# Normalised rows of all four layer norms written by ScalarE, with a second order of the steps

**Profile.** One profiled execution on the slowest core, in us unless ns is written; L12 is line 12 of the kernel. 1 busy time (PEld: TensorE's weight loads), 2 busy tenths in 40 slices (PEclk: granted clock), 3 DMA queues, 4 the chain that ended last, 5 costly groups with the idle time before them and its releaser, 6 DMA issues.

```text
span 832.9 us, 28218 instructions
## 1 busy us (share of the span) xinstructions
PE 729.0 (88%) x13019; PEld 556.3 (67%) x13019; DVE 518.1 (62%) x1081; ACT 360.7 (43%) x593; POOL 52.2 (6%) x107
## 2 busy tenths in 40 slices
PE   4877778999899998999899998999899998978695
PEld 3754556677757776677667776687667775656575
DVE  5656646856667657856677656955776756844430
ACT  3333233554344533663344543662454444622252
POOL 1010000000110011000100011000100011000100
PEclk9986989999999999999999999999999999989998
DMA  7000000000000000000000000000000000000000
GB/s 231 3 14 1 2 17 4 0 2 3 4 2 26 3 4 3 26 1 4 4 1 26 3 5 2 26 2 4 4 0 26 4 3 3 13 2 2 2 13 14
DMA packets 13494, 10.54 MB, mean 13 GB/s; under 512 B 752, under 2 KB 12096, under 8 KB 13376
## 3 DMA queue, kind: packets, MB, share of 16 engines
q1 hardware_dynamic: 13376, 8.74, 3.5%
HBM read 6.64 MB, written 2.10 MB: 10 GB/s over the span
## 4 chain that ended last, share of the span: by engine, by line
PE 58%; DVE 28%; ACT 5%; issue 3%; POOL 2%; SPq 1%; DMA 1%; DVEq 0%; ACTq 0%; POOLq 0%
PE bank L1194 4%; PE bank L1205 4%; PE bank L1198 3%; PE bank L1195 3%; PE bank L947 3%; PE quad L1052 3%; PE bank L1175 2%; PE bank L1011 2%; DVE shared L643 2%; DVE q_amax L633 2%; PE bank L964 2%; DVE rope_c L799 2%; POOL ln_rs L433 2%; PE quad L1023 2%; PE bank L1132 2%
## 5 line engine op out<-in xcount | busy, mean ns | idle before, releaser
L1194 PE MATMUL bank<-hid_f,hh_T 128*128 128x512 f32 x256 | 109.2, 426 | 0.0
L1195 PE MATMUL bank<-hid_f,hh_T 128*128 128x512 f32 x256 | 100.8, 394 | 0.0
L1198 PE MATMUL bank<-hid_f,hh_T 128*128 128x512 f32 x256 | 100.5, 392 | 0.0
L786 DVE TENSOR_REDUCE max_w<-quad 128x16 f32<-128x1536 f32 x32 | 56.2, 1757 | 42.7 <-PE quad L1065 42.7
L1194 PEld LDWEIGHTS bank<-hid_f,hh_T 128*128 128x128 f32 x256 | 48.4, 189 | 11.9 <-issue 0.2
L1198 PEld LDWEIGHTS bank<-hid_f,hh_T 128*128 128x128 f32 x256 | 48.2, 188 | 11.0
L1195 PEld LDWEIGHTS bank<-hid_f,hh_T 128*128 128x128 f32 x256 | 48.4, 189 | 8.5
L431 POOL TENSOR_TENSOR ln_ve<-ln_mv,eps 128x4 f32<-128x4 f32 (+1 forms) x40 | 8.0, 199 | 734.5 <-DVE ln_mv L692 734.5
L825 DVE TENSOR_TENSOR hid_f<-shared,hid_f 128x512 fp32r<-128x512 f32 x64 | 42.8, 687 | 11.3 <-ACT hid_f L567 10.0
L590 ACT ACTIVATE hid_q<-bank,s_cols 128x512 f32<-128x512 f32 x16 | 11.0, 688 | 79.5 <-PE bank L1198 79.5
L558 ACT ACTIVATE hh_nat<-quad 128x1920 f32<-128x1920 f32 x16 | 28.4, 1772 | 36.2 <-PE quad L1111 36.2
(11 more groups left out here) (223 smaller groups left out, 1658.4 us busy)
## 6 DMA issues: line engine op xcount, KB each, us to landing
x_in<-in_L_attn_X_dram SPq DMA_DIRECT2D x8, 256.0 KB, 2.8
hh_nat<-in_L_ffn_h_w_dram SPq DMA_DIRECT2D x2, 1024.0 KB
out_dram<-x_out SPq DMA_DIRECT2D x8, 256.0 KB, 2.4
shared_w<-in_L_ffn_w_w_dram SPq DMA_DIRECT2D x2, 256.0 KB
cst<-in_consts_dram SPq DMA_DIRECT2D x1, 436.0 KB, 3.3
x<-in_L_ffn_w_w_dram SPq DMA_DIRECT2D x1, 256.0 KB
yT_w<-in_L_attn_w_attn_dram SPq DMA_DIRECT2D x1, 192.0 KB, 2.6
shared_w<-in_L_ffn_w_down_dram SPq DMA_DIRECT2D x1, 176.0 KB, 2.6
```

What stands on the lines that cost most here:

```text
L786: dve.tensor_reduce(max_w[:, t, :, :], by_head(quad).rearrange("p r m k n -> p r m (k n)"), AX.X, ALU.max, negate=True).then_inc(v["max"], 1)
L1194: pe.matmul(ps, w[:, 0, k, :], x[:, 0, k, :], start=(k == 0), stop=False)
L1195: pe.matmul(ps, w[:, 1, k, :], x[:, 0, k, :], start=False, stop=False)
L1198: last = pe.matmul(ps, w[:, 0, k, :], x[:, 1, k, :], start=False, stop=(k == NK - 1))
```

**Starting point.**

| | before |
|---|---|
| time, median of 3 runs | 834.71 us (833.15 to 836.97) |
| profiled execution: its time / its span | 834.63 us / 832.9 us |
| PE (TensorE) busy | 729.0 us (88%) |
| DVE (VectorE) busy | 518.1 us (62%) |
| ACT (ScalarE) busy | 360.7 us (43%) |
| POOL (GpSimd) busy | 52.2 us (6%) |
| chain that ended last, by engine | PE 58%, DVE 28%, ACT 5%, issue 3%, POOL 2% |
| one turn in mid-kernel, first c_gate matmul to the next one | 331.75 to 424.65 us of the span |

**Task.**

```python
def _layernorm(x, axis=-1, eps=1e-05):
    m = jnp.mean(x, axis=axis, keepdims=True)
    v = jnp.var(x, axis=axis, keepdims=True)
    return (x - m) / jnp.sqrt(v + eps)

x = L0_attn_X                                          # (8, 512, 128) float32
x = _layernorm(x + _L0_attn_ref(x, Wq, Wk, Wv, Wc, Ltri))   # linear attention, 16 heads of 8
x = _layernorm(x + _L0_ffn_ref(x, w_gate, w_up, w_down))    # fp4-quantised inputs, 352 wide
x = _layernorm(x + _L1_attn_ref(x, w_attn, w_proj))         # softmax over a window of 64 keys
x = _layernorm(x + _L1_ffn_ref(x, w1, w2, h1, h2, w3))      # 128 -> 512 -> 512 -> 512 -> 128, gelu
```

**Patch.** GpSimd makes a bias, minus the mean times 1/sqrt(variance + eps), for all four norms, in two instructions that follow the power. ScalarE writes all normalised rows; VectorE writes none. In ORDER, the step that writes the rows of norm 1 (a_normed2) stands ahead of the turn that reads them; the last steps of the second attention's first half (b_out 0, b_norm 0, b_weigh 2) go to the next turn, behind a_turnq; d_normed moves one turn ahead; parts of the second feed-forward are moved as well. The wait of TensorE for the prologue's weight copies goes from a_gate to a_turnq.

```diff
-        ln_bias = sb("ln_bias", [P, NT])
+        ln_bias = [sb(f"ln_bias{k}", [P, NT]) for k in range(4)]
...
         ORDER = [
-            (0, "a_turnq"), (-1, "b_normed", 0), (-1, "b_out", 1), (0, "a_gate", 0), (-1, "f_quad", 0), (0, "a_up", 0),
-            (-1, "b_norm", 1), (-1, "f_ffn", 1), (0, "a_gate", 1), (-1, "b_normed", 1), (0, "a_up", 1), (-1, "c_turn"),
-            (0, "a_gate", 2), (0, "a_up", 2), (-1, "c_gate", 0), (0, "a_gate", 3), (-1, "c_gate", 1), (0, "a_up", 3),
-            (-1, "c_gate", 2), (-1, "c_gate", 3), (-1, "f_quad", 1), (-1, "c_hidden", 1, 0, 0), (0, "a_quanth", 0, 0),
-            (-1, "c_hidden", 1, 0, 1), (0, "a_quanth", 0, 1), (-2, "d_normed"), (-1, "c_hidden", 1, 1, 0),
-            (-1, "c_hidden", 1, 1, 1), (-1, "c_hidden", 1, 2, 0), (0, "a_turnh", 0), (0, "a_quanth", 1, 0),
-            (-1, "f_quad", 2), (0, "a_quanth", 1, 1), (-1, "c_hidden", 1, 2, 1), (-1, "c_hidden", 1, 3, 0),
-            (-1, "c_hidden", 1, 3, 1), (-1, "c_hidden", 2, 0, 0), (0, "a_turnh", 1), (-1, "c_hidden", 2, 0, 1),
-            (0, "a_down"), (1, "a_turn"), (-1, "c_hidden", 2, 1, 0), (1, "a_proj", 0), (-1, "c_hidden", 2, 1, 1),
-            (0, "a_norm2"), (0, "b_turn"), (1, "a_proj", 1), (0, "a_normed2"), (0, "b_proj"), (0, "b_values", 0),
-            (-1, "d_hidden", 2, 2, 0), (0, "b_values", 1), (1, "a_scores", 0), (1, "a_scores", 1), (0, "b_turnqk"),
-            (1, "a_scores", 2), (1, "a_scores", 3), (0, "b_max", 0), (1, "a_state", 0), (-1, "d_hidden", 2, 2, 1),
-            (0, "b_max", 1), (1, "a_state", 1), (-1, "d_hidden", 2, 3, 0), (0, "b_max", 2), (1, "a_values", 0),
-            (-1, "d_hidden", 2, 3, 1), (1, "a_values", 1), (0, "b_max", 3), (0, "b_split"), (-1, "d_out", 0),
-            (-1, "d_out", 1), (1, "a_y", 0), (1, "a_y", 1), (-1, "d_out", 2), (-1, "d_out", 3), (-1, "d_norm"),
-            (1, "a_y", 2), (1, "a_y", 3), (0, "b_turnm"), (1, "a_norm"), (0, "b_score", 0), (0, "f_ffn", 0),
-            (0, "b_score", 1), (0, "b_weigh", 0), (0, "b_score", 2), (1, "a_normed"), (0, "b_weigh", 1), (1, "a_quant"),
-            (0, "b_out", 0), (0, "b_norm", 0), (0, "b_weigh", 2),
+            (0, "a_turnq"), (-1, "b_out", 0), (-1, "b_norm", 0), (-1, "f_ffn", 1), (-1, "b_weigh", 2), (-1, "b_normed", 0),
+            (0, "a_gate", 0), (-1, "b_out", 1), (0, "a_up", 0), (-1, "b_norm", 1), (-1, "f_quad", 0), (0, "a_gate", 1),
+            (-1, "b_normed", 1), (0, "a_up", 1), (-1, "c_turn"), (0, "a_gate", 2), (-1, "c_gate", 0), (0, "a_up", 2),
+            (-1, "c_gate", 1), (-1, "c_gate", 2), (-1, "c_gate", 3), (0, "a_gate", 3), (0, "a_up", 3), (-1, "f_quad", 1),
+            (-1, "c_hidden", 1, 0, 0), (0, "a_quanth", 0, 0), (-1, "c_hidden", 1, 0, 1), (0, "a_quanth", 0, 1),
+            (-1, "c_hidden", 1, 1, 0), (-1, "c_hidden", 1, 1, 1), (-1, "c_hidden", 1, 2, 0), (0, "a_turnh", 0),
+            (0, "a_quanth", 1, 0), (-1, "c_hidden", 1, 2, 1), (0, "a_quanth", 1, 1), (-1, "c_hidden", 1, 3, 0),
+            (-1, "c_hidden", 1, 3, 1), (-1, "f_quad", 2), (-1, "c_hidden", 2, 0, 0), (0, "a_turnh", 1),
+            (-1, "c_hidden", 2, 0, 1), (0, "a_down"), (-1, "c_hidden", 2, 1, 0), (1, "a_turn"), (0, "a_norm2"),
+            (0, "a_normed2"), (-1, "c_hidden", 2, 1, 1), (1, "a_proj", 0), (-1, "d_hidden", 2, 2, 0), (0, "b_turn"),
+            (1, "a_proj", 1), (0, "b_proj"), (0, "b_values", 0), (-1, "d_hidden", 2, 2, 1), (0, "b_values", 1),
+            (1, "a_scores", 0), (1, "a_scores", 1), (0, "b_turnqk"), (1, "a_scores", 2), (1, "a_scores", 3),
+            (0, "b_max", 0), (1, "a_state", 0), (-1, "d_hidden", 2, 3, 0), (0, "b_max", 1), (1, "a_state", 1),
+            (-1, "d_hidden", 2, 3, 1), (1, "a_values", 0), (0, "b_max", 2), (-1, "d_out", 0), (1, "a_values", 1),
+            (0, "b_max", 3), (-1, "d_out", 1), (0, "b_split"), (1, "a_y", 0), (1, "a_y", 1), (-1, "d_out", 2),
+            (-1, "d_out", 3), (-1, "d_norm"), (1, "a_y", 2), (1, "a_y", 3), (0, "b_turnm"), (1, "a_norm"),
+            (0, "b_score", 0), (1, "a_normed"), (0, "f_ffn", 0), (1, "a_quant"), (0, "b_score", 1), (0, "b_weigh", 0),
+            (-1, "d_normed"), (0, "b_score", 2), (0, "b_weigh", 1),
         ]
...
                 nc.gpsimd.tensor_tensor(ln_ve[:, k, tiles], ln_mv[k][:, tiles, 1], eps[:, tiles], ALU.add).then_inc(l_var[k], 1)
                 pool.wait_ge(l_var[k], n + 1)
                 nc.gpsimd.tensor_tensor(ln_rs[k][:, tiles], ln_ve[:, k, tiles], minus_half[:, tiles], ALU.pow).then_inc(l_rstd[k], 1)
-
-            def d_normed(i):
-
-                pool.wait_ge(l_rstd[3], i + 1)
-                nc.gpsimd.tensor_tensor(ln_bias[:, :], ln_mv[3][:, :, 0], minus_one[:, :], ALU.mult).then_inc(g_negated, 1)
-                pool.wait_ge(g_negated, i + 1)
-                nc.gpsimd.tensor_tensor(ln_bias[:, :], ln_bias[:, :], ln_rs[3][:, :], ALU.mult).then_inc(g_bias, 1)
+                nc.gpsimd.tensor_tensor(ln_bias[k][:, tiles], ln_mv[k][:, tiles, 0], minus_one[:, tiles], ALU.mult).then_inc(l_negated[k], 1)
+                pool.wait_ge(l_rstd[k], n + 1)
+                pool.wait_ge(l_negated[k], n + 1)
+                nc.gpsimd.tensor_tensor(ln_bias[k][:, tiles], ln_bias[k][:, tiles], ln_rs[k][:, tiles], ALU.mult).then_inc(l_bias[k], 1)
...
-            def d_normed(i):
-                act.wait_ge(g_bias, i + 1)
-                for t in range(NT):
-                    last = act.activation(x_out[:, t, :], ln_r[3][:, t, :], ACT.Identity, bias=ln_bias[:, t:t + 1],
-                                          scale=ln_rs[3][:, t:t + 1])
-                last.then_inc(l_step[3], 1)
-
+            def norm_rows(i, k, dst, part=0):
+                tiles = norm_tiles(k, part)
+                act.wait_ge(l_bias[k], NORM_PARTS[k] * i + part + 1)
+                for t in range(tiles.start, tiles.stop):
+                    last = act.activation(dst[:, t, :], ln_r[k][:, t, :], ACT.Identity, bias=ln_bias[k][:, t:t + 1],
+                                          scale=ln_rs[k][:, t:t + 1])
+                last.then_inc(l_step[k], 1)
+
...
+            STEPS = {"d_normed": lambda i: norm_rows(i, 3, x_out), "a_normed": lambda j: norm_rows(j, 0, x1),
...
-            def norm_rows(i, k, dst, part=0):
-
-                n, tiles = NORM_PARTS[k] * i + part, norm_tiles(k, part)
-                dve.wait_ge(l_step[k], 4 * n + 3)
-                dve.wait_ge(l_rstd[k], n + 1)
-                for t in range(tiles.start, tiles.stop):
-                    last = dve.tensor_scalar(dst[:, t, :], ln_r[k][:, t, :], ln_mv[k][:, t, 0:1], ln_rs[k][:, t:t + 1],
-                                             ALU.subtract, ALU.mult)
-                last.then_inc(l_step[k], 1)
-
...
             def a_turnq(j):
                 pe.wait_ge(v["qx"], 10 * (j + 1))
-                turn(ffn_bank(j, TURNQ_BANK), lambda t: xq[:, t, :], p["xqT"])
-
-            def a_gate(j, t):
-                if j == 0 and t == 0:
+                if j == 0:
                     pe.wait_ge(w_act, (len(turns) + 1) // 2)
                     pe.wait_ge(w_dve, len(turns) // 2)
                     pe.wait_ge(w_lo, len(lows))
+                turn(ffn_bank(j, TURNQ_BANK), lambda t: xq[:, t, :], p["xqT"])
+
+            def a_gate(j, t):
                 if t == 0:
                     pe.wait_ge(a["xqT"], j + 1)
                     since(pe, l_step[2], 8 * j - 7)
```

More of the change, by code:

```diff
@@ L229, in build @@
             "sta", "sca", "qx", "hid4", "qh", "rope", "kxw", "max", "split", "rden", "yw", "xlo", "h0", "lo1", "lo2")}
-        g_negated = sem("g_negated")
-        g_bias = sem("g_bias")
+        l_negated = [sem(f"l_negated{k}") for k in range(4)]
+        l_bias = [sem(f"l_bias{k}") for k in range(4)]
         vx_zero = sem("vx_zero")
@@ L447, in _ @@
             STEPS = {"a_weights": a_weights, "a_norm": lambda j: rstd(j, 0), "b_norm": lambda i, half: rstd(i, 2, half), "a_norm2": lambda j: rstd(j, 1),
-                     "d_norm": lambda i: rstd(i, 3), "d_normed": d_normed}
+                     "d_norm": lambda i: rstd(i, 3)}
             pool.wait_ge(zeroed, 2)
@@ L597, in a_weights @@
                 turn_copies(g, g + 1)
-            def d_normed(i):
-                act.wait_ge(g_bias, i + 1)
-                for t in range(NT):
-                    last = act.activation(x_out[:, t, :], ln_r[3][:, t, :], ACT.Identity, bias=ln_bias[:, t:t + 1],
-                                          scale=ln_rs[3][:, t:t + 1])
-                last.then_inc(l_step[3], 1)
-            STEPS = {"d_normed": d_normed, "a_weights": a_weights, "a_turn": a_turn, "a_proj": a_proj, "a_values": a_values, "a_y": a_y, "a_turnq": a_turnq, "a_gate": a_gate, "a_turnh": a_turnh,
+            def norm_rows(i, k, dst, part=0):
[6 more added lines that the diff above has]
+            STEPS = {"d_normed": lambda i: norm_rows(i, 3, x_out), "a_normed": lambda j: norm_rows(j, 0, x1),
```

(13 more changed lines are left out.)

**Outcome.** New time over old: 1.0273, so slower.

| | before | after |
|---|---|---|
| time, median | 833.97 us (4 runs, 833.15 to 836.97) | 856.42 us (4 runs, 855.01 to 858.46) |
| ratio, 95% interval | 1 | 1.0273 (1.0246 to 1.0299): slower |
| profiled execution: span | 832.9 us | 855.2 us |
| DVE busy / ACT busy / POOL busy | 518.1 / 360.7 / 52.2 us | 491.9 / 397.0 / 63.2 us |

The kernel became 2.7% slower, 22.4 us. VectorE was relieved of 26 us of work, and the kernel did not get faster by it. The same turn as ahead of the prediction ran from 339.42 to 435.75 us, 96.3 us instead of 92.9; over the first six whole turns the mean is 2.5 us longer. Of the 22.3 us between the two spans, these six turns make 15.0, the last whole turn 2.9, what stands ahead of them 2.8 and what follows 1.5.

What follows compares the result with a forecast made beforehand. TensorE was taken to set the pace, so the time from a norm's power to its rows counts. 1.55 - 0.35 - 0.5 = 0.7 us a turn, over eight turns 5.6 us, gave 840 us, range 826 to 852 us.

Steps and rivals of the forecast that it cites:

- how much longer a norm takes: From a norm's power to its rows: a whole norm about 0.9 us longer, a half about 0.65 us.
- where it counts: Norm 0 and the second half of norm 2 lie on the path, together adding 1.55 us a turn.
- VectorE's freed time: VectorE's 3.5 us less work a turn, from row writes taken away, shortens nothing.
- the gains from the order: Per turn, 0.35 us off the wait for ScalarE's copy, 0.5 us off that for the second quantisation.
- that the moves of the second feed-forward are free: Matmuls moved ahead of b_turn fill the longer wait for norm 1; no cost of moving them was counted.
- that norm 1 costs nothing: At b_turn, second feed-forward matmuls now ahead of it fill the longer wait for norm 1: 0 us.
- 8 equal turns: Whole kernel: a loss of 0.7 us a turn, taken over eight turns as 5.6 us.

Runs made afterwards that it cites:

- only the later part of the order: Kernel before, rows on VectorE, with the new order only from a_down to the projection of norm 0: 839.83 us, ratio 1.0043.
- the old order with rows on ScalarE: Kernel before's order, all rows on ScalarE; rows of norm 1 moved ahead of b_turn, those of norm 0 behind the first exponential: 869.53 us, ratio 1.0415.

**Why the prediction was wrong.**

The prediction was 840 us, 826 to 852; the kernel took 856.42 us. It forecast a loss of 0.7 us a turn, 5.6 us; the loss was 22.4 us.

The main cause of the loss is the longer way from the power on GpSimd to the written rows. With the whole new order kept and the rows of norms 0 to 2 given back to VectorE, the time was 839.47 us, 0.54% above the kernel before instead of 2.73%. That makes 17.9 us for the rows, where 12.4 us were forecast (8 x 1.55), and 4.5 us for the order, where a gain of 6.8 us was forecast (8 x 0.85).

**Right: how much longer a norm takes.** Forecast were 0.9 us for a whole norm and 0.65 us for a half, from two more GpSimd instructions and slower rows. Measured, from power to rows: 1.22 us became 2.19 us for norm 0 (0.96 more), 0.70 us became 1.41 us for half of norm 2 (0.71 more). Four rows on ScalarE take 1.65 us, 482 ns for one, on VectorE 1.12 us. The Trainium skill, "ScalarE: Activation LUTs", section "ACT is a hardware spline evaluator", under "What ACT_TABLE_LOAD costs", gives 280 ns + 0.833 ns an element for a 128-row instruction with its bias from memory, about 93 ns for each such operand, and 93 ns of overlap between neighbours. An estimate by it is 480 ns for one of these rows with scale and bias, and 1.64 us for four; the trace agrees, with 482 ns and 1.65 us.

**Right for the stretch that holds norms 0 and 2: where it counts.** Norm 0 and the second half of norm 2 were put on the path, 1.55 us a turn. The stretch that holds both runs from ScalarE's copy behind b_turnm to its copy behind c_turn. It grew from 24.12 to 25.58 us; with norm 0 alone back on VectorE it got 0.96 us shorter, with norm 1 back not at all. Norm 2 was not tried alone. That the stretch grew by less than 0.96 and 0.71 us together is 0.20 us that VectorE gained: its reciprocal for the second half no longer stands behind the rows of the first half. The prediction had VectorE's freed time shorten nothing, so its 1.55 us came close in part by luck. Without the two GpSimd instructions that make the bias (which leaves the mean in the rows), the stretch got 0.93 us shorter and the kernel took 844.81 us, 0.95% above the kernel before: the bias is the larger part of the stretch's growth, ScalarE's slower rows the smaller.

**Wrong: the gains from the order.** The step was that ScalarE's copy of the transposed quantised rows, awaited for 0.7 us (half counted), and 0.5 us of the wait for the second quantisation come off the turn, 0.85 us. The waits did shrink (the copy's to nothing, the quantisation's from 1.6 to 0.9 us), but the turn did not. With the new order and rows on VectorE the stretch with norms 0 and 2 took 24.11 us, before 24.12 us. VectorE's chain of quantisation, reciprocals and norm 2 ends last there: from the rows of norm 0 to those of norm 2's second half it took 17.86 us before and 17.85 us in the new order. TensorE's wait went elsewhere, to the quotient that VectorE makes in this chain, which was awaited 16.0 us over the kernel instead of 12.0. The trace of the kernel before had shown that wait already, 1.5 us in the turn, and the prediction left it out. The next stretch, up to the copy behind b_turn, holds the second quantisation. It took 37.27 us with the whole new order and 37.23 us with only the later part of it, which leaves the steps around that quantisation as they were: its shorter wait won nothing.

**Wrong: that the moves of the second feed-forward are free.** A price of theirs was left out of the sum. With only the later part of the order, which holds these moves, and rows on VectorE, the kernel took 839.83 us, 0.43% more than before: 1.4 us of matmuls went ahead of b_turn, and the stretch behind it got only 0.2 us shorter. Together with the missing gains this makes 11 of the 17 us by which the forecast fell short.

**Wrong for the kernel: that norm 1 costs nothing.** In mid-kernel the moved matmuls hide it nearly, as forecast: with its rows alone given back to VectorE, the stretch up to b_turn's copy got 0.2 us shorter. But the kernel then took 849.73 us, 1.41% above the kernel before on the same chip instead of 2.73%, and the slowest of these four runs (851.43 us) was faster than the fastest of the whole change (855.01 us). That covers the other 5.5 us by which the forecast fell short. Of the 7.4 us between the two traces, the last whole turn makes 3.8. In it nothing is left to hide norm 1, and b_turn waited 1.45 us for its rows instead of 0.49; but TensorE's clock differed as well. What norm 0 and norm 1 save when given back cannot be added: with norm 0 alone back (849.21 us, 1.44%) the last turn got 3.3 us shorter too.

**Left out: the ends of the kernel and the clock.** The sum was 8 equal turns. Between the spans with rows on VectorE and with the whole change, 837.5 and 855.2 us, six turns make 9.4 us of 17.7. The first copy of b_turnm came 2.5 us later (121.39 against 118.92 us), the last whole turn took 5.1 us more (90.47 against 85.36 us), and what follows it 0.7 us. In that turn TensorE's granted clock was 0.76 to 0.80 of 2.4 GHz in one trace and 1.00 in the other. The kernel before had such a fall there too, behind a wait of b_turn of 1.94 us, and its last turn took 87.55 us; and norm 0 given back alone, with b_turn still waiting 1.46 us, kept the clock up. So not all of the 5.1 us is shown to be the change's.

What stays open: what makes the order's own 4.5 us, and how much of the clock's falls belongs to any one part.

**What to carry to other kernels.**

When work goes to an idle engine, count the time from its last input to its result with every helper instruction that the new form needs: scale and bias needed two more dependent instructions on a third engine, 0.5 us for each norm, where the old engine was idle anyway. A wait of the busiest engine that disappears is a gain only if the chain that ends the stretch gets shorter with it. A step put into a busy engine's list also waits for whatever stands ahead of it: in the old order with rows on ScalarE, the rows of norm 1 began 1.65 us after their bias was ready, and b_turn's copy came 2.4 us later in each turn. And a cost that other work hides in mid-kernel can stand open in the last turn, where that work has run out.

**What the runs showed of the hardware.**

TensorE's clock fell after some short idle times and not after others. With the new order and rows on VectorE, TensorE had nothing from 397.8 to 399.84 us, and from about 401.2 us it worked at 1.2 GHz for some 3 us (windows of that kernel: length, busy time and count of each engine, then the granted clock, as a share of 2.4 GHz):

```profile
390.00:397.50 7.50, 7.41 (x311) 6.41 (x315) 3.53 (x9) 3.84 (x6) 0.00 (x0) 1.00 0.02 4
397.50:400.00 2.50, 0.48 (x29) 0.37 (x23) 0.60 (x7) 0.60 (x1) 1.56 (x4) 1.00 0.00 0
400.00:405.00 5.00, 5.00 (x63) 3.73 (x62) 2.17 (x11) 1.33 (x2) 1.22 (x3) 0.66 0.03 7
```

The same place before had 1.21 us of idle time and kept its clock. But the wait's length does not settle it. In the last turn b_turn waited 1.94 us for norm 1 in the kernel before, 1.45 us with the whole change, and 1.46 us with norm 0 on VectorE. TensorE's timeline of these three in this order (transposes, then the projection):

```profile
736.28 0.66 PE L885 MATMUL quad<-cst,x 128*128 128x128 f32 x4 [1.94 <-DVE x L701]
737.62 3.06 PE L1023 MATMUL quad<-a_T,yT_w 128*128 128x256 f32 x8 [0.69 <-ACT yT_w L529]
```

```profile
756.51 0.66 PE L865 MATMUL quad<-cst,x 128*128 128x128 f32 x4 [1.45 <-ACT x L600]
757.85 3.59 PE L1003 MATMUL quad<-a_T,yT_w 128*128 128x256 f32 x8 [0.69 <-ACT yT_w L526]
```

```profile
752.33 0.66 PE L878 MATMUL quad<-cst,x 128*128 128x128 f32 x4 [1.46 <-ACT x L602]
753.67 1.99 PE L1016 MATMUL quad<-a_T,yT_w 128*128 128x256 f32 x8 [0.69 <-ACT yT_w L528]
```

The same eight matmuls took 3.06, 3.59 and 1.99 us: the clock fell in the first two. A difference of some us between single traces of this kernel can so be the clock's, and the comparison of stretches in turns without such a fall says more than that of spans. The idle time that the profile puts to "issue", up to 2.0 us ahead of b_turnm, has no releaser in the trace; its cause was not tried.
